# A perceiver block on one core: earlier weight sums and evacuations in the first attention chunk, another order of engines in the last stage

## The chip, the cores and the metric

The kernel runs on one core of a Trainium2 chip. The core has a matrix engine (TensorE, PE in the profile), a vector engine (VectorE, DVE), a scalar engine (ScalarE, ACT), a slower general vector engine (GpSimd, POOL), and a queue engine that issues transfers (SyncE, SP). Each engine runs its own instructions in the order in which the program lists them, and waits on semaphores for the others. The metric is the device time of one execution in microseconds (us); lower is better.

## What is computed

A block of three layers on `x` of 32 x 64 rows of 256 numbers (2048 rows): cross-attention to a context, self-attention with 16 query heads on 4 key heads, and a gated MLP whose rows and weights are rounded to a few levels.

```python
x = x + _L0_xattn_ref(_layernorm(x, axis=-1), ctx_512, L0_xattn_Wq, L0_xattn_Wkv_expand, L0_xattn_Wout)
x = x + _L0_attn_ref(_layernorm(x, axis=-1), L0_attn_Wq, L0_attn_Wk, L0_attn_Wv, L0_attn_Wo)
x = x + _L0_ffn_ref(_layernorm(x, axis=-1), L0_ffn_norm_w, L0_ffn_w_gv, L0_ffn_w_out)

# the last layer: both factors of each product are rounded
def _act_quant(a):
    scale = QB / jnp.clip(jnp.max(jnp.abs(a), axis=-1, keepdims=True), 1e-05)
    q = jnp.clip(jnp.round(a * scale), -QB, QB) / scale
def _weight_quant(w):
    s = jnp.clip(jnp.mean(jnp.abs(w)), 1e-05)
    q = jnp.clip(jnp.round(w / s), -1.0, 1.0) * s
h = _rmsnorm(x, norm_w)
gv = _bitlinear(h, w_gv)
value, gate = jnp.split(gv, 2, axis=-1)
h = value * jax.nn.silu(gate)
h = _bitlinear(h, w_out)
return residual + h
```

The mean of `abs(w)` needs all MLP weights before any of them can be rounded; the row maximum of `h` needs a whole row before it can be rounded.

## The kernel before

The 2048 rows are 16 tiles of 128 rows, in 4 chunks of 4 tiles. The program has three phases, each written out by hand for each engine: the order of an engine's work is the order of the code in its block (`@block.tensor`, `@block.vector`, `@block.scalar`, `@block.gpsimd`, `@block.sync`), and the semaphores carry every dependence between engines.

**Phase 1** is the cross-attention (to about 117 us of the span). **Phase 2** is the self-attention. A call `phase_2(c, first, more)` goes through the 16 heads of chunk `c` as 8 pairs `i`. For a pair TensorE forms the scores, VectorE takes the row maximum and subtracts it (L1135, L1137), ScalarE takes the exponential (L801), VectorE sums and divides (L1148, L1150, L1152), TensorE transposes the probabilities (L392 from `sc_sb`), ScalarE copies them out of PSUM (L813, `pT_sb`). Between these steps TensorE projects the queries of the next pair (`project_q`, two heads, banks 0 and 1 in turn; VectorE evacuates each with `evacuate_q`, L917), and `weight_v` multiplies the probabilities of two pairs by the values (L1466). ScalarE and VectorE then evacuate the high and the low part of the attention output (`evacuate_o` L710, `o_low` L1015), and `project_o` applies the output projection, head by head (six matmuls each). A product in full precision is three passes, L1218, L1219 and L1220.

The first chunk has extra work in this loop. Its values are projected while it runs (`v_front_2`, evacuated by ScalarE at L706), and so are its third and fourth key heads (`k_front_2`, evacuated by VectorE at L911). The sums of `abs(w)` over the MLP weights run on ScalarE in four slices, `sum_slices(0)` to `sum_slices(3)` (L716), one in each of the first four pairs; SP loads slice `k + 1` into the place of slice `k` once ScalarE is through with it (`load_slices`, L434).

`weight_v(c, 0, 0)` waits in TensorE's order for the four value tiles of the chunk (`p2_ve`). A later `project_q` of the first chunk, head 9, takes the PSUM bank of key head 3, and so waits for that head's evacuation (`p2_ke`).

**Phase 3** is the MLP, one tile of rows `j` at a time. TensorE forms gates and values (`gate_value(t, h)`, two halves `h`, L1510), ScalarE applies Silu (`gate`, L745), VectorE multiplies (`hidden`, L1074), takes the row maximum (`hidden_max`, L1079) and three small factors (`hidden_factors`, L1085 to L1089), GpSimd rounds (`round_half`, L542), TensorE transposes (`transpose_hidden`, L389), ScalarE evacuates (`evacuate_hiddenT`, L761), TensorE applies the second matrix (`down`, L1542), ScalarE scales (`scale_output`, L772, into one of two `ys` buffers), GpSimd adds to the rows (`add_rows`, L548), and SP stores the tile. `gate_value(t, h)` waits until `hidden(t - 1, h)` has emptied its banks.

The rows of the last chunk reach phase 3 late. After its last `project_o`, ScalarE copies the sums (`evacuate_yT`, L720), TensorE transposes them (`transpose_y`, L392), and VectorE adds them to the rows (`update_residual`, L1036), which waits for the transposes and stands in VectorE's order at tile 2 between `hidden` and `hidden_max`. `down(0)` waits for these adds. Then follow, at tiles set by `centred_at(d)`, `mlp_stats`, `centre_unit` (VectorE, L1051), `weigh_rows` (GpSimd, L552) and `unit_factors` (VectorE, L1059 to L1066) for the last pairs of tiles. `normalise_residual` and `add_residual` (GpSimd, L556, L561) prepare the residual rows of tiles 12 to 15, one piece per tile of the loop.

`scale_output(t)` waits until `add_rows(t - 2)` has read the same `ys` buffer (`p3_y`). In the last round of the loop ScalarE has `scale_output(14)` ahead of `evacuate_hiddenT(15)`.

## Time and profile before

| what | us |
|---|---|
| median of 3 runs | 505.5 (504.55 to 512.32) |
| the profiled execution, device time | 504.04 |
| its span, first to last instruction | 502.2 |
| TensorE busy | 475.7 (95%) |
| VectorE busy | 359.4 (72%) |
| ScalarE busy | 218.3 (43%) |
| GpSimd busy | 198.1 (39%) |

The busy time of an engine is its own, whatever the others do. TensorE's is modelled from pipelined matmuls. The granted clock of TensorE was 0.999 of full speed as a mean over the span. The chain of work that ended last is TensorE's for 82% of the span and VectorE's for 8%. The times of the sections below are in us from the start of the span.

### The profile page before, as it was taken

What the parts mean: (1) busy time and instruction counts of PE and PEld (TensorE: products, weight loads), DVE (VectorE), ACT (ScalarE), POOL (GpSimd) and SP (SyncE); (2) the same over time, 40 slices, a digit from 0 to 9 for tenths busy, and PEclk for the clock granted to TensorE, in tenths of its full rate; (3) what the DMA queues carried; (4) which work ended last, traced back from release to release, by engine and by line L of the source; (5) the groups of instructions that cost most, each with busy time, mean ns of one, the idle gap of its engine ahead of it and who ended that gap; (6) DMA issues with size and microseconds to landing.
All of it is one profiled execution on the core that took longest, in us unless ns stands there. A gap on an engine that the chain in (4) does not pass through costs nothing.

```text
span 502.2 us, 10118 instructions
## 1 busy us (share of the span) xinstructions
PE 475.7 (95%) x4151; PEld 358.9 (71%) x4160; DVE 359.4 (72%) x760; ACT 218.3 (43%) x336; POOL 198.1 (39%) x190
## 2 busy tenths in 40 slices
PE   8799999999879999999999999999999999977796
PEld 4576767777667787778787777778777777654454
DVE  5877787766487985458885655987556876689995
ACT  4666565640643222323232333232333323386796
POOL 4323444250000599999224000140300052237885
PEclk9999999999999999999999999999999999999999
DMA  4724233420240011111000000000000000001011
GB/s 118 210 40 151 53 103 69 139 65 1 75 157 1 8 41 52 50 43 33 1 1 1 2 1 0 1 1 1 0 1 2 1 1 0 1 10 34 28 37 64
DMA packets 21341, 20.08 MB, mean 40 GB/s; under 512 B 9136, under 2 KB 17200, under 8 KB 21296
## 3 DMA queue, kind: packets, MB, share of 16 engines
q1 hardware_dynamic: 20832, 18.98, 13.2%
q8 instruction: 33, 0.54, 0.5%
q10 hardware_dynamic: 464, 0.46, 0.4%
q14 instruction: 12, 0.10, 0.1%
HBM read 15.76 MB, written 2.10 MB: 36 GB/s over the span
## 4 chain that ended last, share of the span: by engine, by line
PE 82%; DVE 8%; issue 3%; ACT 3%; POOL 2%; DMA 1%; ACTq 0%; SPq 0%; POOLq 0%; DVEq 0%
PE psum L1218 16%; PE psum L1220 15%; PE psum L1219 15%; PE psum L392 7%; PE psum L1466 7%; PE psum L1574 7%; PE psum L1306 3%; PE psum L1284 3%; PE psum L1510 3%; PE psum L1374 2%; PE psum L1542 1%; ACT pT_sb L645 1%; DVE hid L1074 1%; DMA xres<-x 1%; PE psum L1367 1%
## 5 line engine op out<-in xcount | busy, mean ns | idle before, releaser
L1135 DVE TENSOR_REDUCE small<-psum 128x8 f32<-128x512 f32 x32 | 22.1, 690 | 66.3 <-PE psum L1574 66.3
L710 ACT CAST oT_hi<-psum 128x512 fp32r<-128x512 f32 x64 | 34.4, 589 | 67.1 <-PE psum L1466 66.9
L486 POOL TENSOR_TENSOR rstd<-veps,power 128x4 f32<-128x4 f32 (+1 forms) x11 | 13.8, 1256 | 115.7 <-DVE mv L865 115.7
L1218 PE MATMUL psum<-oT_hi,wo_hi 128*128 128x512 f32 x128 | 55.6, 434 | 0.0
L813 ACT COPY pT_sb<-psum 128x512 f32<-128x512 f32 x32 | 18.8, 588 | 79.4 <-PE psum L392 79.4
L1218 PE MATMUL psum<-hT_hi,wq_hi 128*128 128x512 f32 x128 | 51.3, 400 | 1.2 <-DVE kT L911 1.1
L917 DVE TENSOR_TENSOR qT_sb<-psum,cosq 128x512 f32<-128x512 f32 x64 | 43.8, 684 | 11.6 <-PE psum L1220 11.3
L1220 PE MATMUL psum<-oT_lo,wo_hi 128*128 128x512 f32 x128 | 50.9, 397 | 0.0
L1219 PE MATMUL psum<-oT_hi,wo_lo 128*128 128x512 f32 x128 | 50.6, 395 | 0.0
L1220 PE MATMUL psum<-hT_lo,wq_hi 128*128 128x512 f32 x128 | 50.1, 392 | 0.0
L1219 PE MATMUL psum<-hT_hi,wq_lo 128*128 128x512 f32 x128 | 50.0, 390 | 0.0
L1015 DVE TENSOR_TENSOR oT_lo<-psum,oT_hi 128x512 fp32r<-128x512 f32 x64 | 43.2, 680 | 5.6 <-ACT oT_hi L710 5.6
L392 PE MATMUL psum<-ident,sc_sb 128*128 128x128 f32 x288 | 39.6, 273 | 2.2 <-DVE sc_sb L1152 1.9
L801 ACT ACTIVATE sc_sb<-sc_sb 128x512 f32<-128x512 f32 x32 | 20.3, 633 | 47.2 <-DVE sc_sb L1137 47.2
L1574 PEld LDWEIGHTS psum<-kT,qT_sb 128*64 128x64 f32 x1024 | 32.4, 138 | 10.9 <-issue 9.8
L392 PEld LDWEIGHTS psum<-ident,sc_sb 128*128 128x128 f32 x288 | 33.6, 140 | 8.1 <-DVE sc_sb L1152 3.3
L1510 PE MATMUL psum<-wgv,uT_sb 128*128 128x512 bf16 x119 | 29.1, 379 | 10.5 <-DVE hid L1074 10.2
L1466 PE MATMUL psum<-pT_sb,v_sb 64*128 64x256 f32 x256 | 36.3, 402 | 1.2 <-ACT v_sb L706 0.8
L1574 PE MATMUL psum<-kT,qT_sb 128*64 128x64 f32 x1024 | 36.9, 225 | 0.6 <-DVE qT_sb L917 0.6
L552 POOL TENSOR_TENSOR sc_sb<-sc_sb,norm_w 128x256 f32<-128x256 f32 x16 | 12.2, 770 | 59.1 <-DVE sc_sb L1051 59.1
L1466 PEld LDWEIGHTS psum<-pT_sb,v_sb 64*128 64x128 f32 x256 | 22.2, 186 | 13.0 <-issue 11.2
L528 POOL TENSOR_SCALAR stage<-stage,winv 128x512 f32<-128x512 f32 x12 | 24.2, 2014 | 16.8 <-DVE winv L1030 16.8
(154 smaller groups left out, 1074.3 us busy)
## 6 DMA issues: line engine op xcount, KB each, us to landing
stage<-a_wq SPq DMA_DIRECT2D x8, 256.0 KB, 3.7
stage<-a_wo SPq DMA_DIRECT2D x8, 256.0 KB, 2.8
wgv<-f_wgvT SPq DMA_DIRECT2D x4, 512.0 KB, 3.9
stage<-f_wgvT SPq DMA_DIRECT2D x8, 256.0 KB, 2.6
out<-xres SPq DMA_DIRECT2D x16, 128.0 KB, 1.7
xres<-x SPq DMA_DIRECT2D x3, 512.0 KB, 5.1
kbd<-kraw SPq DMA_DIRECT2D x48, 32.0 KB, 2.2
wdown<-f_woutT SPq DMA_DIRECT2D x4, 256.0 KB, 4.2
```

The lines of the kernel that those rows point to most:

```text
L392: return nc.tensor.matmul(dst, src, idn, start=True, stop=True, is_transpose=True)
L528: nc.gpsimd.tensor_scalar(st, st, winv[:, which:which + 1], 1.0, ALU.mult, ALU.min).then_inc(s_pq, 1)
L710: nc.scalar.copy(o_rows(oT_hi, g, s, e), bank(4 + e).rearrange("p (t h q) -> p t h q", t=2, h=GH)).then_inc(p2_oh, 1)
L917: nc.vector.tensor_tensor(qT2[:, h % 2, :, :], bank(h % 2).rearrange("p (b k) -> p b k", b=CB), per_batch(cosq), ALU.mult).then_inc(p2_qe, 1)
L1015: nc.vector.tensor_tensor(o_rows(oT_lo, g, s, e), bank(4 + e).rearrange("p (t h q) -> p t h q", t=2, h=GH), f32(o_rows(oT_hi, g, s, e)), A ...
L1135: nc.vector.tensor_reduce(small[:, 4, 0:CB], ps, AX.X, ALU.max).then_inc(p2_mx, 1)
L1218: nc.tensor.matmul(dst, w_hi, m_hi, start=k == 0, stop=False)
L1219: nc.tensor.matmul(dst, w_lo, m_hi, start=False, stop=False)
L1220: return nc.tensor.matmul(dst, w_hi, m_lo, start=False, stop=k == nk - 1)
L1466: last = nc.tensor.matmul(psum[:, 4 + e, (t % 2) * 2 * P:(t % 2 + 1) * 2 * P], v_sb[rows, t, g * AD:(g + 1) * AD], pT2[rows, g % 2, t, :], ...
L1510: last = nc.tensor.matmul(bank(b), uT_sb[:, t % SLOTS, k * P:(k + 1) * P], wgv[:, k, c0:c0 + HALF], start=k == 0, stop=k == KD - 1)
L1574: last = nc.tensor.matmul(psum[e * SQ:(e + 1) * SQ, 3, b * SQ:(b + 1) * SQ], qT2[:, e, b, :], kT[:, i // 2, b * SQ:(b + 1) * SQ], start=Tr ...
```

## The change

No instruction is added or removed, but for one: the kernel issues the same work in another order, and one wait is split. In the first chunk, `sum_slices(i)` moves on ScalarE from behind the value copies to right behind the exponential; `evacuate_q(c, 5)` moves on VectorE from ahead of the sum of pair 1 to behind its division; `evacuate_k(c, 3)` moves ahead of the `o_low` pair of pair 3; and `weight_v(c, 0, s)` waits for two value tiles for `s = 0` and for four for `s = 1`, in every chunk. At the end of phase 2, the Silu table is loaded ahead of the last four evacuations, the first gates stand elsewhere among the last output projections, and `transpose_y` stands behind the gates of tile 3. In phase 3, GpSimd adds rows of tile `t - 3` in step `t` instead of `t - 2`, weighs rows ahead of that add, and has its residual pieces at other steps; VectorE centres and takes the row maxima of the late pairs ahead of the factors of the hidden tile, not behind, and the factors of unit 5 come after tile 1, not after tile 0.

```diff
@@ GpSimd
-            first_late = centred_at(UNITS - 2) + 1
+            pieces = [5, 6, 8, 9, 10, 11, 12, 13]
             for t in range(TILES):
                 if t < LAST:
                     round_half(t, 0)
                 round_half(t, 1)
-                if t >= 2:
-                    add_rows(t - 2)
-                if t == 3:
-                    inv_root(2, CHUNKS - 1, 3 * CHUNKS, n_uses=2)
                 for d in (UNITS - 2, UNITS - 1):
                     if t == centred_at(d):
                         weigh_rows(2 * d)
                         weigh_rows(2 * d + 1)
-                if 0 <= t - first_late < 2 * CT:
-                    late = (CHUNKS - 1) * CT + (t - first_late) // 2
-                    if (t - first_late) % 2 == 0:
+                if t >= 3:
+                    add_rows(t - 3)
+                if t == 3:
+                    inv_root(2, CHUNKS - 1, 3 * CHUNKS, n_uses=2)
+                if t in pieces:
+                    late = (CHUNKS - 1) * CT + pieces.index(t) // 2
+                    if pieces.index(t) % 2 == 0:
                         normalise_residual(late)
                     else:
                         add_residual(late)
+            add_rows(LAST - 2)
             add_rows(LAST - 1)
@@ ScalarE
                     nc.scalar.activation(s2_sb, s2_sb, ACT.Exp).then_inc(p2_e, 1)
+                    if first and i < CHUNKS:
+                        sum_slices(i)
...
                         v_front(c, 2 * i + 1)
-                    if first and i < CHUNKS:
-                        sum_slices(i)
...
             phase_2(CHUNKS - 1, False, False)
+            nc.scalar.preload_act_table(ACT.Silu)
             for j in range(CT):
                 evacuate_o(CHUNKS - 1, AG - 1, j // 2, j % 2)
-            nc.scalar.preload_act_table(ACT.Silu)
-            phase_3([-1, 0])
+            phase_3([-1, 0, 1])
             evacuate_yT(CHUNKS - 1)
-            gate(2, 0)
-            gate(2, 1)
             phase_3(range(2, TILES + 2))
@@ VectorE
-                    if j < TILES:
-                        hidden_factors(j)
-                    if j == 3:
-                        mlp_stats(CHUNKS - 1)
                     for d in range(LATE + 2, UNITS):
                         if j == centred_at(d):
                             centre_unit(d)
                         if j == centred_at(d) + 1:
                             unit_factors(d)
+                    if j < TILES:
+                        hidden_factors(j)
+                    if j == 3:
+                        mlp_stats(CHUNKS - 1)
...
-                    if first and i < 2:
+                    if first and i == 0:
                         evacuate_q(c, 2 * i + 3)
...
+                    if first and i == 3:
+                        evacuate_k(c, 3)
                     for b, g, s in weighted:
                         if filled:
                             o_low(b, g, s, 0)
                         o_low(b, g, s, 1)
-                    if first and i == 3:
-                        evacuate_k(c, 3)
-                    if i < PAIRS - 1 and not (first and i < 2):
+                    if i < PAIRS - 1 and not (first and i == 0):
                         evacuate_q(c, 2 * i + 3)
...
-            phase_3([0])
+            phase_3([0, 1])
             unit_factors(LATE + 1)
-            phase_3(range(1, TILES))
+            phase_3(range(2, TILES))
@@ TensorE
                 pe.wait_ge(p2_pe, c * PAIRS + 2 * g + 2)
-                if g == 0 and s == 0:
-                    pe.wait_ge(p2_ve, c * CT + CT)
+                if g == 0:
+                    pe.wait_ge(p2_ve, c * CT + 2 * s + 2)
...
                         gate_value(j + 1, 1)
+                    if j == 2:
+                        transpose_y(CHUNKS - 1)
                     if j < TILES:
                         transpose_hidden(j - 1)
...
             weight_v(c, g, 1)
+            gate_value(0, 1)
             project_o(c, h + 3)
-            gate_value(0, 1)
+            gate_value(1, 0)
+            gate_value(1, 1)
             project_o(c, h + 4)
-            gate_value(1, 0)
             project_o(c, h + 5)
-            gate_value(1, 1)
+            gate_value(2, 0)
             project_o(c, h + 6)
+            gate_value(2, 1)
             project_o(c, h + 7)
-            gate_value(2, 0)
-            gate_value(2, 1)
-            transpose_y(c)
             transpose_hidden(0)
             phase_3(range(2, TILES + 2))
```

**ScalarE, first chunk, pairs 0 and 1.** `sc_sb` is the exponential, `pT_sb` the copy of the transposed probabilities, `v_sb` the value copies, `wgv` and `wdown` the two sums of a slice. Before:

```order
L801 ACTIVATE sc_sb<-sc_sb 128x512
L813 COPY pT_sb<-psum 128x4x128
L706 COPY v_sb<-psum 128x512 x2
L716 ACTIVATE wgv,wabs<-wgv 128x1024
L716 ACTIVATE wdown,wabs<-wdown 128x512
L801 ACTIVATE sc_sb<-sc_sb 128x512
L813 COPY pT_sb<-psum 128x4x128
```

With the change (its line numbers are one higher, or three):

```order
L802 ACTIVATE sc_sb<-sc_sb 128x512
L717 ACTIVATE wgv,wabs<-wgv 128x1024
L717 ACTIVATE wdown,wabs<-wdown 128x512
L816 COPY pT_sb<-psum 128x4x128
L707 COPY v_sb<-psum 128x512 x2
L802 ACTIVATE sc_sb<-sc_sb 128x512
L717 ACTIVATE wgv,wabs<-wgv 128x1024
```

The second exponential no longer stands behind the first slice's sums; the copy of the probabilities now stands behind a slice's sums.

**VectorE, first chunk, pair 1.** `small` and `sc_sb` are the steps of the softmax, `qT_sb` the evacuated queries. Before:

```order
L1137 TENSOR_TENSOR sc_sb<-psum,small 128x512
L917 TENSOR_TENSOR qT_sb<-psum,cosq 128x512 x2
L1148 TENSOR_REDUCE small<-sc_sb 128x8
L1150 RECIPROCAL small<-small 128x8
L1152 TENSOR_TENSOR sc_sb<-sc_sb,small 128x512
```

With the change:

```order
L1136 TENSOR_TENSOR sc_sb<-psum,small 128x512
L916 TENSOR_TENSOR qT_sb<-psum,cosq 128x512
L1147 TENSOR_REDUCE small<-sc_sb 128x8
L1149 RECIPROCAL small<-small 128x8
L1151 TENSOR_TENSOR sc_sb<-sc_sb,small 128x512
L916 TENSOR_TENSOR qT_sb<-psum,cosq 128x512
```

One query evacuation of the two has moved behind the division.

**TensorE, end of the last output projections.** `wgv,uT_sb` are gate halves (four matmuls a half), `oT_*,wo_*` the last passes of head 15, `ident,sc_sb` is `transpose_y`, `ident_h,hidr` a `transpose_hidden`, `wdown,hidT` is `down(0)`. Before:

```order
L1218 MATMUL psum<-oT_hi,wo_hi 128x512
L1219 MATMUL psum<-oT_hi,wo_lo 128x512
L1220 MATMUL psum<-oT_lo,wo_hi 128x512
L1510 MATMUL psum<-wgv,uT_sb 128x512 x8
L392 MATMUL psum<-ident,sc_sb 128x128 x8
L389 MATMUL psum<-ident_h,hidr 128x128 x8
L1510 MATMUL psum<-wgv,uT_sb 128x512 x8
L389 MATMUL psum<-ident_h,hidr 128x128 x8
L1542 MATMUL psum<-wdown,hidT 128x256 x8
```

With the change:

```order
L1217 MATMUL psum<-oT_hi,wo_hi 128x512
L1218 MATMUL psum<-oT_hi,wo_lo 128x512
L1219 MATMUL psum<-oT_lo,wo_hi 128x512
L389 MATMUL psum<-ident_h,hidr 128x128 x8
L1509 MATMUL psum<-wgv,uT_sb 128x512 x8
L392 MATMUL psum<-ident,sc_sb 128x128 x8
L389 MATMUL psum<-ident_h,hidr 128x128 x8
L1541 MATMUL psum<-wdown,hidT 128x256 x8
```

The gates of tile 2 went ahead, between earlier heads, and the gates of tile 3 and one `transpose_hidden` now stand ahead of `transpose_y`.

## Rows read from the trace of the kernel before

**Rows 1.** Busy us by stretch: length, PE, PEld, DVE, ACT, POOL, clock, DMA, GB/s.

```profile
117.00:154.00 37.00, 32.33 (x289) 25.21 (x289) 22.92 (x48) 16.56 (x35) 1.45 (x2) 1.00 0.24 79
154.00:416.00 262.00, 262.00 (x2004) 207.68 (x2004) 184.43 (x382) 80.33 (x137) 99.96 (x71) 1.00 0.04 12
...
446.00:497.00 51.00, 40.08 (x320) 25.93 (x324) 46.57 (x106) 41.05 (x63) 39.58 (x53) 1.00 0.11 35
```

**Rows 2.** Timeline, first chunk, pairs 0 and 1: start, duration, engine, line, [idle before it <- releaser].

```profile
121.32 0.63 ACT L801 ACTIVATE sc_sb<-sc_sb 128x512 f32<-128x512 f32 x1 [4.18 <-DVE sc_sb L1137]
...
126.97 1.08 ACT L716 ACTIVATE wgv<-wgv 128x1024 f32<-128x1024 f32 x1
127.34 0.69 DVE L1137 TENSOR_TENSOR sc_sb<-psum,small 128x512 f32<-128x512 f32 x1
128.35 0.69 DVE L917 TENSOR_TENSOR qT_sb<-psum,cosq 128x512 f32<-128x512 f32 x1 [0.31 <-PE psum L1220]
128.63 0.64 ACT L801 ACTIVATE sc_sb<-sc_sb 128x512 f32<-128x512 f32 x1
130.32 0.67 DVE L1148 TENSOR_REDUCE small<-sc_sb 128x8 f32<-128x512 f32 x1
130.64 0.39 PE L1220 MATMUL psum<-wkv_lo,hT_hi 128*128 128x512 f32 x1
132.01 0.65 PE L392 MATMUL psum<-ident,sc_sb 128*128 128x128 f32 x4 [0.98 <-DVE sc_sb L1152]
132.42 0.48 PE L1218 MATMUL psum<-wkv_hi,hT_hi 128*128 128x512 f32 x1
134.83 1.13 PE L1466 MATMUL psum<-pT_sb,v_sb 64*128 64x256 f32 x8 [0.77 <-ACT v_sb L706]
```

**Rows 3.** Timeline, first chunk, pair 3.

```profile
148.25 1.28 DVE L1015 TENSOR_TENSOR oT_lo<-psum,oT_hi 128x512 fp32r<-128x512 f32 x2
149.45 0.68 DVE L911 TENSOR_TENSOR kT<-psum,cosk 128x512 f32<-128x512 f32 x1
150.18 0.50 PE L1218 MATMUL psum<-hT_hi,wq_hi 128*128 128x512 f32 x1 [1.14 <-DVE kT L911]
```

**Rows 4.** DMA issues by line: queue, count, KB each, median us from issue to landing.

```profile
wdown<-f_woutT SPq DMA_DIRECT2D x4, 256.0 KB, 4.2
```

**Rows 5.** Timeline, last output projections and first gates.

```profile
425.63 1.08 ACT L710 CAST oT_hi<-psum 128x512 fp32r<-128x512 f32 x2 [2.10 <-PE psum L1466]
...
429.58 0.51 PE L1218 MATMUL psum<-oT_hi,wo_hi 128*128 128x512 f32 x1
430.32 1.29 DVE L1015 TENSOR_TENSOR oT_lo<-psum,oT_hi 128x512 fp32r<-128x512 f32 x2 [2.78 <-ACT oT_hi L710]
430.79 1.28 ACT L830 ACT_TABLE_LOAD   x1
432.81 1.41 DVE L1074 SCALAR_TENSOR_TENSOR hid<-psum,rowx,silu 128x512 f32<-128x512 f32 x2 [1.20 <-ACT silu L745]
439.65 1.90 PE L1510 MATMUL psum<-wgv,uT_sb 128*128 128x512 bf16 x8
441.39 1.04 PE L392 MATMUL psum<-ident,sc_sb 128*128 128x128 f32 x8
442.26 0.61 PE L389 MATMUL psum<-ident_h,hidr 128*128 128x128 f16 x8
442.98 1.40 DVE L1036 TENSOR_TENSOR xres<-xres,psum 128x256 f32<-128x256 f32 x4
```

**Rows 6.** VectorE's waits from 428 to 502 us: total us, times, longest.

```profile
DVE hid L1074 <- ACT silu L745: 3.0, 4, 1.2
...
DVE rowx L1059 <- POOL sc_sb L552: 1.2, 4, 0.4
```

**Rows 7.** Timeline, end of the program.

```profile
496.08 0.69 POOL L542 TENSOR_SCALAR hidr<-hid,rowf 128x512 f32<-128x512 f32 x1 [0.47 <-DVE rowf L1088]
496.81 1.01 ACT L772 ACTIVATE ys<-psum,rowf 128x256 f32<-128x256 f32 x2
```

## Prediction, made before the changed kernel was run

> **What bounds the kernel now.** I read the busy time by stretch first, then the timeline where an engine idles. From 154 to 416 us TensorE is busy for the whole 262.00 us [rows 1]: nothing that the change does there can show, and a start that comes earlier is carried through unchanged. There are two other places. In the first attention chunk (117 to 154 us) TensorE works 32.33 of 37.00 us, so at most 4.7 us can be had there. In the MLP stage (446 to 497 us) VectorE works 46.57 of 51.00 us and TensorE 40.08 [rows 1]: VectorE sets the pace, with 4.4 us to be had. The view of waits says for what VectorE waits there and just before: 3.0 us for Silu in four waits, 1.2 us for GpSimd's weighed rows in four [rows 6].
>
> **First chunk, pair 1.** The exponential began at 128.63, right behind the sums of a slice that had begun at 126.97; its input was ready at 127.34 + 0.69 = 128.03. With the sums moved it starts 0.6 earlier and ends at about 128.7. VectorE evacuates the one query left ahead of it from 128.35 to 128.35 + 0.69 = 129.04, and then sums. From the start of the sum to TensorE's transposes were 132.01 - 130.32 = 1.69 us, so these could start at 130.7. TensorE's last matmul ahead of them ends at 130.64 + 0.39 = 131.03 whatever VectorE does, so they start then: the 0.98 us of waiting is gone. What is late next is the second query, evacuated behind the division from 130.7 to 131.4; the value projection behind the transposes waits for its bank. The transposes hold TensorE for 132.42 - 132.01 = 0.41, to 131.44, so it starts at about 131.45, where it was 132.42: **1.0 us**. Behind it stood 0.77 us of waiting for the last value copy ahead of the value product at 134.83. The product now needs the first two copies alone, made in pair 0: **0.8 us** more. The second half of the wait, for all four tiles, falls a pair later, when both are long copied. All of these are [rows 2].
>
> **First chunk, pair 3.** Head 9's projection waited 1.14 us for key head 3, which VectorE evacuated at 149.45 behind two `o_low`. Put ahead of them it runs from 148.25 to 148.93, and TensorE follows 0.05 later, as at 150.18 against 150.13: at 148.98, **1.2 us** earlier. The two `o_low` now end at 148.93 + 1.28 = 150.2 [rows 3]; their reader comes behind head 9, which takes about 1.5 us (below), at 150.5, so they are just hidden, with 0.3 to spare. If they were not, that is the loss.
>
> **Sum of the first chunk: -3.0.** Bounds: the two waits alone that surely go, 0.77 and 1.14, give -1.9 [rows 2, 3]; all of the idle time in the stretch gives -4.7 [rows 1]. Three waits with a named cause make up 2.9 of it, so I take -3.0. The moved slice sums cost nothing if they lie in ScalarE's wait for the transposes: 1.66 us (126.97 to 128.63) behind an exponential that ends at 121.95, 128.7 and so on, ahead of copies that wait for transposes [rows 2]: between 121.95 and the first value copies, and between 128.7 and 131.7 in pair 1.
>
> **End of phase 2.** The table load of 1.28 us leaves the place between the last evacuation and the first Silu (430.79) [rows 5]. At its new place ScalarE has idled 2.10 us for TensorE, ahead of 425.63, so the load is hidden there; uncovered it would cost its 1.28. So the first `hidden` can start when VectorE ends its `o_low`, 430.32 + 1.29 = 431.6, not at 432.81. This 1.2 us is not on the path, because VectorE soon meets `update_residual`, which waits for `transpose_y`. In front of that, TensorE had from 429.58 to 441.39 five heads and five gate halves, 11.8 us. It still has those ten. It has in addition one `transpose_hidden`, 0.6, and the two gate halves of tile 3, which take as long as those of tile 2: 441.39 - 439.65 = 1.74 (so a head is some (11.8 - 5 x 0.87) / 5 = 1.5). And the first half of tile 1's gates comes right behind one gate half and one head, at 429.58 + 0.9 + 1.5 = 432.0, and must wait for the first `hidden` half, 431.6 + 0.7, and a semaphore: about 0.4. So `transpose_y` begins at about 441.4 + 0.6 + 1.7 + 0.4 = 444.1; I take 444.0, as modelled ends overlap. It takes 1.04, and `update_residual` starts at 445.0, where it was 442.98 [rows 5]: **+2.0 us**. VectorE has then no other work: tile 2's last gate half ends one head ahead of the last head's end, at 441.8 - 1.5 = 440.3, Silu and `hidden` take 0.7 each, to 441.7; so it idles for about 3.2 us, and `down(0)`, the row maximum of tile 2 and the gates of tile 4 are all behind that add. Bounds: the difference in VectorE's work done elsewhere cannot bring it below 0 (TensorE would have to do 2.3 us of work in no time), nor above the whole wait, 3.2.
>
> **MLP stage.** VectorE does the same instructions in another order. What can go are its waits for the weighed rows, 1.2 us in all [rows 6]: GpSimd weighed them behind an `add_rows` that waited for ScalarE, and now does it straight behind the rounding, and one whole tile of VectorE's work lies between. I take **-1.2**; the bounds are 0 and, with the two later Silu waits of the four gone too (3.0 less 1.2 and less about 1.1 of the first two), -1.9 [rows 6]. Moving the factors behind the centring delays the rounding of two tiles by some 1.4 us; each has a tile of VectorE's time, about 3 us (51.00 us for some 15 tiles and the row work [rows 1]), until the buffer is wanted again, so I cost it at nothing; without that cover it is 1.4 us a time. An add one tile later costs nothing until the last tiles. There `scale_output(14)` needs the add of tile 12, which now comes behind the last rounding, 496.08 + 0.69 + 0.7 = 497.5, where the second of the two scalings ran from about 497.3 [rows 7], and the last evacuation stands behind it: **+0.2**.
>
> **Sum:** -3.0 + 2.0 - 1.2 + 0.2 = -2.0, against this execution's own 504.04: 502.0. That execution lay 0.5 us below the fastest of the three runs and 1.5 below their median; between the two I add 0.9, and predict **502.9**.
>
> **A rule against it.** The granted clock is 1.00, the upper of its two levels (2.4 GHz), in every stretch of rows 1, though TensorE works only 40.08 of 51.00 us in the MLP stage. The change adds a spell there: TensorE waits for `update_residual`, then for tile 3, then for tile 4, in waits of 1 to 2 us each. If the clock fell to 1.2 GHz for two tiles, TensorE's work in them (40.08 / 15 = 2.7 us a tile, an estimate from rows 1) would double: +5.4, and 502.9 would be 508.3. The rows speak against it, since no wait grows beyond what this stage has already. The Trainium skill, "TensorE: Matmul & The Clock Gate", section "HAM oscillation — how this bites in real kernels", says that a kernel whose bursts of matmuls are split by long waits falls back to the low clock at each of them; by it the sum would be the second figure, if these waits were long enough.
>
> **The rivals.**
> 1. The waits for weighed rows come back: VectorE reaches the maxima earlier too and meets GpSimd in its rounding. Then the -1.2 is not had: 504.1. For it: GpSimd is busy 39.58 of 51.00 us [rows 1].
> 2. `update_residual` starts no later than before: the 1.2 us by which the first `hidden` comes earlier let TensorE close up between its gates and heads, and the +2.0 is 0: 500.9. Against it: the added 2.3 us of work stand in TensorE's order, which idled for next to nothing there.
> 3. The slices land too late, and it ends slower than before. ScalarE ends slice 0's sums at 121.32 + 0.63 + 1.66 = 123.6; SP then issues two loads, and the last lands 4.2 us after its issue [rows 2, 4], at about 128.2, ahead of the 128.7 at which it is wanted. The probability copy of pair 1 stands behind these sums and could start at 131.03 + 0.65 = 131.7; so the sums must start by 130.0, and from a landing later than 6.0 us after the issue (124.0) every microsecond is lost. From 8.0 us the gain of 2.0 is gone; at 10 us the time is 502.9 + 4.0 = 506.9. Nothing else loads then.
> 4. The clock, as above: 508.3.
>
> **Chances.** The forecast 0.52, rival 1 0.18, rival 2 0.20, rival 3 0.04, rival 4 0.06. A measurement of this kernel can tell about 2% (10 us) from no change. No case reaches 2% either way: faster 0.02, the same 0.96, slower 0.02, which leaves room for an unnamed one. The range takes in rivals 1 and 2 with another microsecond for the bounds of the first chunk and for the spread of the three runs: 499.9 to 505.6; rivals 3 and 4 lie outside.
>
> **What would show it.** In the changed profile: the transposes of pair 1 with no wait before them, the value product behind them without one for the copies, head 9 at about 3 us less than 150.18, and no idle TensorE from there to 413; then a new wait of about 3 us of `update_residual` for TensorE's transposes, and no wait of VectorE for GpSimd's weighed rows. If VectorE shows no such wait, the forecast of +2.0 is wrong and the time lower. If the probability copies of the first chunk wait behind slice sums, rival 3 is at work.

## The result, and the profile after

| | before | after |
|---|---|---|
| median of the runs compared (lowest to highest), us | 507.64 (504.55 to 512.32) | 500.44 (499.26 to 500.84) |
| ratio, 95% interval | | 0.9865, 0.9825 to 0.9906 |
| profiled execution: time, span, us | 504.04, 502.2 | 500.36, 498.6 |
| mean granted clock of that execution | 0.999 | 0.997 |

The forecast was 502.9 in 499.9 to 505.6: the median lies inside, 2.5 us below the forecast. Two things differ from the prediction and must be kept apart. The profiled span is 3.6 us shorter, where 2.0 were forecast; and the medians differ by 7.2 us, twice as much. (The median of before is now that of four runs; the prediction had three of them, with 505.5.)

I compare the two traces at marks that the change does not touch, so that each term of the sum can be read by itself. The first mark is VectorE's subtraction of pair 1 (127.34 in [rows 2]); the next is head 9 (150.18 in [rows 3]). Timeline of the changed kernel in the first chunk (start, duration, engine, line, work, idle time and its releaser):

```profile
127.88 0.69 DVE L1136 TENSOR_TENSOR sc_sb<-psum,small 128x512 f32<-128x512 f32 x1
...
131.41 0.60 PE L392 MATMUL psum<-ident,sc_sb 128*128 128x128 f32 x4
...
133.37 1.13 PE L1465 MATMUL psum<-pT_sb,v_sb 64*128 64x256 f32 x8
...
146.94 0.66 PE L392 MATMUL psum<-ident,sc_sb 128*128 128x128 f32 x4 [0.96 <-DVE sc_sb L1151]
147.54 0.50 PE L1217 MATMUL psum<-hT_hi,wq_hi 128*128 128x512 f32 x1
```

The transposes of pair 1, the value product and head 9 have lost their waits of 0.98, 0.77 and 1.14 us [rows 2, 3]. Phase 1, which the change does not touch, happened to be 127.88 - 127.34 = 0.54 longer in this execution; head 9 is 2.64 earlier all the same, so the first chunk gave 3.18.

For the later marks the kernel before needs four rows more (VectorE: `hidden` of tiles 4 and 9, the centring between them, the last `finish`):

```profile
451.08 1.40 DVE L1074 SCALAR_TENSOR_TENSOR hid<-psum,rowx,silu 128x512 f32<-128x512 f32 x2
...
454.30 1.49 DVE L1051 TENSOR_SCALAR sc_sb<-xres,mv,rstd 128x256 f32<-128x256 f32 x2
...
473.63 1.40 DVE L1074 SCALAR_TENSOR_TENSOR hid<-psum,rowx,silu 128x512 f32<-128x512 f32 x2
...
499.54 0.48 DVE L1103 SCALAR_TENSOR_TENSOR xres<-psum,rowf,xres 128x256 f32<-128x256 f32 x1 [1.06 <-PE psum L1542]
```

The same marks in the changed kernel:

```profile
442.12 1.41 DVE L1035 TENSOR_TENSOR xres<-xres,psum 128x256 f32<-128x256 f32 x4 [2.99 <-PE psum L392]
...
450.34 1.40 DVE L1073 SCALAR_TENSOR_TENSOR hid<-psum,rowx,silu 128x512 f32<-128x512 f32 x2
...
452.90 0.72 DVE L1050 TENSOR_SCALAR sc_sb<-xres,mv,rstd 128x256 f32<-128x256 f32 x2
...
459.02 1.41 DVE L1073 SCALAR_TENSOR_TENSOR hid<-psum,rowx,silu 128x512 f32<-128x512 f32 x2 [0.80 <-ACT silu L746]
...
469.81 1.40 DVE L1073 SCALAR_TENSOR_TENSOR hid<-psum,rowx,silu 128x512 f32<-128x512 f32 x2
...
495.95 0.48 DVE L1102 SCALAR_TENSOR_TENSOR xres<-psum,rowf,xres 128x256 f32<-128x256 f32 x1 [1.29 <-PE psum L1541]
```

| stretch | forecast | measured | from the rows |
|---|---|---|---|
| phase 1 (not changed) | 0 | +0.54 | 127.88 - 127.34 |
| first chunk | -3.0 | -3.18 | 147.54 - 150.18 - 0.54 |
| end of phase 2, to tile 4 | +2.0 | +1.90 | 450.34 - 451.08 + 2.64 |
| MLP, tile 4 to tile 9 | -1.2 | -3.08 | 19.47 - 22.55 |
| tile 9 to the end | +0.2 | +0.23 | 26.14 - 25.91 |
| sum | -2.0 | -3.59 | -4.13 without phase 1 |

Three terms came out as forecast. The MLP term is 1.9 us larger; it holds a loss too, the 0.80 us for which tile 6 waits for Silu. The last term has the cause that it was given: in a kernel shown below, in which the add of tile 12 stands ahead of the last rounding again, tile 9 to the end takes 25.92 us, as before. The waits of VectorE from 424 to 499 us (total, times, longest) show that the 1.2 us for GpSimd's weighed rows in [rows 6] are gone, and that the forecast wait for TensorE's transposes is there with 3.0:

```profile
DVE xres L1035 <- PE psum L392: 3.0, 1, 3.0
DVE hid L1073 <- ACT silu L746: 2.8, 4, 1.3
```

### The profile page after: what moved, and what is told of

Its sections match the earlier page's. It is cut to its first block, busy times and chain, and to the rows that moved or that the text cites. A ratio compares the mean times of both kernels' runs of the same rounds, so it can differ in the third digit from the quotient of the medians.

```text
span 498.6 us, 10127 instructions
## 1 busy us (share of the span) xinstructions
PE 477.9 (96%) x4160; PEld 359.6 (72%) x4160; DVE 357.0 (72%) x760; ACT 218.0 (44%) x336; POOL 197.6 (40%) x190
## 4 chain that ended last, share of the span: by engine, by line
PE 84%; DVE 9%; issue 2%; ACT 2%; POOL 1%; DMA 1%; ACTq 0%; POOLq 0%; DVEq 0%
PE psum L1217 17%; PE psum L1219 15%; PE psum L1218 15%; PE psum L392 8%; PE psum L1465 7%; PE psum L1575 7%; PE psum L1509 4%; PE psum L1305 3%; PE psum L1283 3%; PE psum L1373 2%; DVE hid L1073 2%; ACT pT_sb L646 1%; PE psum L1541 1%; PE psum L389 1%; DVE rowf L1078 1%
## 5 line engine op out<-in xcount | busy, mean ns | idle before, releaser
L1509 PE MATMUL psum<-wgv,uT_sb 128*128 128x512 bf16 x128 | 31.4, 386 | 5.2 <-DVE hid L1073 5.2
L542 POOL TENSOR_SCALAR hidr<-hid,rowf 128x512 f32<-128x512 f32 x31 | 21.1, 692 | 25.3 <-DVE rowf L1087 19.2
```

Of the source, the lines that this page charges most:

```text
L1509: last = nc.tensor.matmul(bank(b), uT_sb[:, t % SLOTS, k * P:(k + 1) * P], wgv[:, k, c0:c0 + HALF], start=k == 0, stop=k == KD - 1)
```

## What made the MLP term larger: the orders, one at a time

The runs below are compared by their profiled executions, mark against mark, with the drift of phase 1 taken off; the median of all runs of each kernel stands beside them. Each kernel is the one named with the edit shown; the edits are shortened, some to words.

**The change in two halves.** First the first chunk's edits alone, then all the others alone.

```diff
 # kernel before, ScalarE / VectorE / TensorE of the first chunk (in words)
+  sum_slices(i) behind the exponential
+  evacuate_q(c, 5) behind the division;  evacuate_k(c, 3) ahead of o_low
+  weight_v(c, 0, s) waits for 2 * s + 2 value tiles
```

> The kernel before with the edits of the first attention chunk alone (slice sums behind the exponential, one query later, key head 3 ahead of the two o_low, the value product's wait in halves). If the terms of the sum stand each by themselves, TensorE's head 9 comes 3.2 us earlier behind the end of phase 1, all of it reaches the end, and the span is 3.0 to 3.2 us shorter than the 502.2 of before: 499.1. A rival: part of the gain is had only together with the tail's edits (VectorE or ScalarE were ahead there anyway); then it is less than 2.5.

> The kernel before with the edits of the tail alone (end of phase 2, the order of the row work in the MLP stage, GpSimd's adds), the first attention chunk as before. By the shifts between the two traces: update_residual +1.8 behind its old place, the MLP stage -3.1, the end +0.2: span 1.1 us shorter than before, 501.1. By the prediction's own terms (+2.0, -1.2, +0.2): 1.0 us longer, 503.2.

With the first chunk's edits, the same two marks (subtraction of pair 1 at 127.46, second half of the value product at the end of phase 2 at 425.47, where it was 428.52) give -3.05 - 0.12 = -3.17. The end does not show it in this execution, for a reason told below (the clock): span 502.4, median of twelve runs 502.01 us. In the seven of the twelve with a granted clock of 0.999 or more the spans are 498.8 to 500.3, median 499.9, against 502.8 for the runs of before at that clock: -2.9, as expected. With the tail's edits alone, VectorE's rows are these:

```profile
455.26 1.40 DVE L1073 SCALAR_TENSOR_TENSOR hid<-psum,rowx,silu 128x512 f32<-128x512 f32 x2
...
473.91 1.40 DVE L1073 SCALAR_TENSOR_TENSOR hid<-psum,rowx,silu 128x512 f32<-128x512 f32 x2
...
500.05 0.48 DVE L1102 SCALAR_TENSOR_TENSOR xres<-psum,rowf,xres 128x256 f32<-128x256 f32 x1 [1.29 <-PE psum L1541]
```

The end is 0.51 later than before's 499.54, with 2.24 us of drift in phase 1 (the clock fell there, 20 to 24 us): -1.7. The prediction's own terms, which make the tail 1.0 us longer, are out. The other reading, -1.1, has the 0.80 us wait of the changed kernel in it and would be -1.9 without; the wait is not in this execution. Tile 4 to tile 9 takes 18.65 us, 3.9 less than before. At a clock of 0.999 or more its spans are 500.4 to 501.1 (three of the seven runs; the median of all seven is 502.99 us), 2.0 under before's 502.8. The halves add up: -3.17 and -1.73 make -4.90, and the changed kernel's -4.13 is -4.93 without the 0.80 us. Neither needs the other.

**VectorE's order undone, then GpSimd's.** The first run has the edit below; the second leaves VectorE as it is in the changed kernel and puts back GpSimd's whole order of before.

```diff
 # changed kernel, VectorE phase_3
+  hidden_factors(j); mlp_stats       # here, as before
   centre_unit(d); unit_factors(d)
-  hidden_factors(j); mlp_stats
```

> The changed kernel, but VectorE makes the hidden factors ahead of the centring and of the unit factors, as the kernel before does. Theory 1 (VectorE's centring runs at half its speed while GpSimd rounds): GpSimd rounds during both centrings, each pair takes 1.46 us instead of 0.73, and the span is 1.5 us longer than the changed kernel's 498.6: 500.1. Theory 2 (the centring is slow for another reason, such as the place in the stage): pairs and span do not change. Against both, an earlier rounding could bring weighed rows earlier; these show no wait in the changed kernel, so nothing is to be had.

> The changed kernel, but GpSimd's order in the MLP stage is that of before (the add of tile t-2 ahead of weighing the rows). Theory 1 (as the prediction costed it): the add waits for ScalarE again, the weighed rows come later, VectorE waits for them at both pairs of maxima, and the span is 1.0 to 2.0 us longer than the changed kernel's 498.6. Theory 2 (VectorE's new order alone took those waits away): no wait for weighed rows, no change of the span. Either way the last tile comes 0.2 us earlier, since the add of tile 12 stands ahead of the last rounding again.

Tile 4 to tile 9 in the four combinations, us:

| | GpSimd's order of before | GpSimd's new order |
|---|---|---|
| VectorE's order of before | 22.55 | 19.93 |
| VectorE's new order | 23.11 | 18.65 (changed kernel: 19.47 with the 0.80 us wait) |

VectorE's new order is worth 1.3 us, but only with GpSimd's, and loses 0.6 without it; GpSimd's is worth 2.6 alone and 4.5 with VectorE's. In the first run the span is only 0.4 longer than the changed kernel's (499.6 with 0.57 of drift), where 1.5 were expected, since the 0.80 us wait is not in it; the median of six runs is 501.31 us. In the second, theory 1 was right and far too small: expected +1 to +2 us, measured +4.9 at the end (501.81 - 495.95, less 0.93 of drift), of which 1.4 come behind tile 9, where the clock fell. The median of twelve runs is 506.09 us and the ratio to before 0.9971 (0.9939 to 1.0004), where the changed kernel has 0.9865. The waits of VectorE with GpSimd's order of before under VectorE's new one, and the first pair's rows (GpSimd's add waits for ScalarE, the two weighings stand behind it, the maxima behind these):

```profile
DVE rowx L1057 <- POOL sc_sb L552: 2.9, 4, 1.3
DVE sc_sb L1049 <- POOL rstd L486: 0.6, 1, 0.6
```

```profile
457.74 0.73 POOL L548 TENSOR_TENSOR xres<-xres,ys 128x256 f32<-128x256 f32 x1 [0.90 <-ACT ys L772]
458.43 1.41 POOL L552 TENSOR_TENSOR sc_sb<-sc_sb,norm_w 128x256 f32<-128x256 f32 x2
...
459.19 0.42 DVE L1057 TENSOR_REDUCE rowx<-sc_sb 128x1 f32<-128x256 f32 x1 [1.12 <-POOL sc_sb L552]
```

VectorE asks for the weighed rows some 0.5 us sooner, since the factors stand behind them now, and GpSimd starts to weigh later, since its rounding waits for factors that come behind the centring; so the late rows cost 2.9 us of waiting instead of 1.2. (The last 0.2 us of the expectation, at the end, do not show: a fall of the clock at 474 to 480 costs more there.)

**Why the same instruction got shorter.** In the run with VectorE's old order the theory was right in kind and half in size: pairs of 1.03 us, not 1.46. The lengths of the single centring instructions in the MLP stage tell why (count; shortest, median, longest in ns): before, the changed kernel, and VectorE's old order with GpSimd's new one.

```profile
L1051 DVE TENSOR_SCALAR sc_sb<-xres,mv,rstd x4: 731/786/810, 454.3 to 467.8; 128x256 f32<-128x256 f32 x4
```

```profile
L1050 DVE TENSOR_SCALAR sc_sb<-xres,mv,rstd x4: 403/404/406, 452.9 to 465.0; 128x256 f32<-128x256 f32 x4
```

```profile
L1050 DVE TENSOR_SCALAR sc_sb<-xres,mv,rstd x4: 405/557/710, 454.0 to 465.8; 128x256 f32<-128x256 f32 x4
```

In the kernel before, GpSimd is at work already when each pair starts, rounding beside the first pair and adding rows beside the second, and all four centrings are long:

```profile
454.25 1.39 POOL L542 TENSOR_SCALAR hidr<-hid,rowf 128x512 f32<-128x512 f32 x2
...
467.00 0.73 POOL L548 TENSOR_TENSOR xres<-xres,ys 128x256 f32<-128x256 f32 x1 [1.49 <-ACT ys L772]
```

With VectorE's old order and GpSimd's new one GpSimd starts to round 0.07 us behind the first centring of a pair: the first is short, the second long. In the changed kernel GpSimd idles beside the first pair, and beside the second its add ends 0.23 us behind the start: all are 404 ns. To make GpSimd's work the only difference, I gave it a pass that nothing waits for.

```diff
 # changed kernel, GpSimd, ahead of round_half(t, 0) for the two t behind which VectorE centres
+  pool.wait_ge(p3_hm, t + 1)
+  nc.gpsimd.tensor_scalar(pT_sb[:, 0, :], pT_sb[:, 0, :], 1.0, 0.0, ALU.mult, ALU.add)...
```

> The changed kernel with one pass of GpSimd more, over 128x1024 values that nobody uses, started at the end of the row maximum of the two tiles behind which VectorE centres a pair of tiles, so that GpSimd works during both centrings. Nothing else waits for it: GpSimd's next work, the rounding, needs factors that come behind the centring. Theory 1 (centring is slowed by a working GpSimd): each pair takes about 1.46 us instead of 0.73, and the span is 0.75 us longer (the second pair; the first is taken up by the 0.80 us for which the next tile waits for Silu) to 1.5 us longer than 498.6. Theory 2 (GpSimd's work does not touch VectorE): pairs stay at 0.73, span unchanged.

```profile
L1058 DVE TENSOR_SCALAR sc_sb<-xres,mv,rstd x4: 405/770/1136, 452.5 to 464.6; 128x256 f32<-128x256 f32 x4
```

```profile
452.50 1.46 DVE L1058 TENSOR_SCALAR sc_sb<-xres,mv,rstd 128x256 f32<-128x256 f32 x2
452.68 1.13 POOL L547 TENSOR_SCALAR pT_sb<-pT_sb 128x1024 f32<-128x1024 f32 x1 [0.92 <-DVE rowf L1086]
```

The pairs take 1.46 and 1.45 us, and the end, 496.29 with 0.43 us less of phase 1, is 0.77 later than in the changed kernel: the expected 0.75. The median of six runs is 501.24 us. The first pair's loss is taken up by the wait for Silu, the second's is not. The longest centring, 1136 ns, is as long as GpSimd's pass, and the pair ends 0.15 us behind that pass (453.96 and 453.81); the first centring of the kernel before, 0.79 us from 454.30, ends 0.15 behind the first rounding, 0.69 us from 454.25. So a centring that meets a running pass of GpSimd is held until that one ends, rather than slowed by a fixed factor. Not every instruction of VectorE is: the row maxima take 1.22 us beside a working GpSimd as beside an idle one. The Trainium skill, "SBUF — State Buffer", section "🔬 SBUF: two separate sides", says that GpSimd shares a pair of ports with those instructions of VectorE that run in a two-port mode or have two inputs in SBUF, that whichever instruction starts first has the pair to its end, and that the other is blocked; the 405, 1136 and 1.13 agree with it. That the centring runs in such a mode no run here shows.

## The first chunk: which edit did it

Two runs have the first chunk's edits in the kernel before, each without one of them: the first leaves the slice sums in their old place, the second keeps the second query ahead of the sum of pair 1.

> The kernel before with the edits of the first chunk but one: the slice sums stay where they were (behind the value copies); one query later, key head 3 ahead, value product's wait in halves. As the prediction put it, the exponential of pair 1 then waits behind the sums again (128.63 in the trace of before), TensorE's transposes of pair 1 wait about 0.98 us as before and the 1.0 us of the first term is not had; the second query comes later besides, which can cost up to 0.3. Head 9 then comes 1.7 to 2.0 us earlier behind the row maximum of pair 1 than before, where all four edits gave 3.16. Rival: the order of VectorE alone did it, and it is 3.0.

> The kernel before with the edits of the first chunk but one: VectorE still evacuates two queries ahead of the sum of pair 1; slice sums moved, key head 3 ahead, value product's wait in halves. The exponential ends at about 128.7, but VectorE is done with the second query only at about 129.7 and the transposes can start 1.69 us later, at 131.4, where TensorE is ready at 131.03: about 0.6 us of the first term's 1.0 are had, and head 9 comes 2.6 us earlier (3.16 with all four).

By the two marks, all four edits give 3.17 us; without the moved sums 2.83 (427.09 - 428.52, drift 1.40); with the second query kept ahead of the sum 1.99 (426.67 - 428.52, drift 0.14). Both expectations were wrong the same way: the query's move carries the first term, and the slice sums' move is worth 0.3; the 1.99 are the other two terms, 0.8 and 1.2. (In whole spans the 0.3 can't be told from the spread: at a clock of 0.999 or more they are 499.0 to 499.7 without the moved sums and 498.8 to 500.3 with all four edits. The medians are 503.14 us in eight runs and 502.70 in three.) The rows without the moved sums:

```profile
129.74 0.69 DVE L917 TENSOR_TENSOR qT_sb<-psum,cosq 128x512 f32<-128x512 f32 x1 [0.31 <-PE psum L1220]
...
130.69 0.69 DVE L1148 TENSOR_REDUCE small<-sc_sb 128x8 f32<-128x512 f32 x1 [0.26 <-ACT sc_sb L801]
...
132.26 0.68 DVE L917 TENSOR_TENSOR qT_sb<-psum,cosq 128x512 f32<-128x512 f32 x1
132.40 0.66 PE L392 MATMUL psum<-ident,sc_sb 128*128 128x128 f32 x4
133.00 0.50 PE L1218 MATMUL psum<-wkv_hi,hT_hi 128*128 128x512 f32 x1
```

and with the query kept:

```profile
129.86 0.69 DVE L917 TENSOR_TENSOR qT_sb<-psum,cosq 128x512 f32<-128x512 f32 x1 [0.69 <-PE psum L1220]
130.47 0.68 DVE L1148 TENSOR_REDUCE small<-sc_sb 128x8 f32<-128x512 f32 x1
...
132.16 0.66 PE L392 MATMUL psum<-ident,sc_sb 128*128 128x128 f32 x4 [0.98 <-DVE sc_sb L1152]
```

VectorE's second query waits 0.69 us for its projection, so the sum stands behind TensorE, not behind the exponential; an exponential that comes 0.6 earlier changes nothing there. With the query gone, VectorE waits only 0.26 for an exponential that still stands behind the slice sums, and TensorE's transposes do not wait at all. What is late then is the query behind the division: it is evacuated to 132.94, and the value projection behind the transposes starts at 133.00, which less 1.40 of drift is 0.35 later than with all four edits (131.79 less 0.54). That is the 0.3.

## The end of phase 2, and a kernel that beats both

```diff
 # changed kernel, TensorE
   transpose_hidden(0)
+  transpose_y(c)                   # ahead of tile 3's gates, not behind them
   phase_3(range(2, TILES + 2))     # and without its transpose_y at j == 2
```

> The changed kernel with TensorE's transpose_y behind transpose_hidden(0), ahead of the two gate halves of tile 3, where it was before the change in respect of these. If the late transposes are what costs the 1.8 us at the end of phase 2, update_residual starts 1.3 to 1.7 us earlier (at about 440.6 where it was 442.12), VectorE's wait for TensorE shrinks from 3.0 to about 1.5, and the span is about 1.3 us shorter than the changed kernel's 498.6: 497.3; if the granted clock no longer falls for tile 5, another 0.8. Rival: VectorE meets the gates of tile 3 instead, which come 1.0 us later now, and the gain is under 0.5.

```profile
439.32 1.09 PE L392 MATMUL psum<-ident,sc_sb 128*128 128x128 f32 x8 [0.64 <-ACT sc_sb L721]
...
440.45 1.42 DVE L1035 TENSOR_TENSOR xres<-xres,psum 128x256 f32<-128x256 f32 x4 [2.12 <-PE psum L392]
```

`update_residual` comes 0.85 earlier (442.12 - 440.45, less 0.82 of drift), and so does the end (median of six runs 499.81 us): less than the 1.3 expected, since the transposes now wait 0.64 us for ScalarE's copy of what they turn, which tile 3's gates had covered. The wait that is left, 2.1 us, has room for work that VectorE does anyway:

```diff
 # as above, and VectorE phase_3, j == 2
+  hidden_max(j); hidden_factors(j)
   update_residual(CHUNKS - 1)
-  hidden_max(j); hidden_factors(j)
 # GpSimd: add_rows(12) ahead of round_half(15, 1)
```

> The changed kernel with the transposes behind transpose_hidden(0) as in the run e5_turn_early, with VectorE's row maximum and factors of tile 2 ahead of update_residual instead of behind it, and with GpSimd's add of tile 12 ahead of the last rounding. In e5_turn_early VectorE still waits 2.1 us for the transposes; the maximum and the factors (1.22 + 0.5) fill 1.5 to 1.7 of these. Expected against the changed kernel: -0.85 (measured in e5_turn_early) - 1.5 - 0.2 = -2.5 us, a span of 496.1 where phase 1 is as long. Rival: the next thing is late, the Silu of tile 3 (its gates come behind the transposes now), and at most half of the 1.5 is had.

```profile
439.72 1.22 DVE L1080 TENSOR_REDUCE rowf<-hid 128x1 f32<-128x1024 f32 x1
...
441.81 1.41 DVE L1037 TENSOR_TENSOR xres<-xres,psum 128x256 f32<-128x256 f32 x4 [0.37 <-PE psum L392]
...
443.40 1.61 DVE L1075 SCALAR_TENSOR_TENSOR hid<-psum,rowx,silu 128x512 f32<-128x512 f32 x2 [0.17 <-ACT silu L748]
```

The wait is down to 0.37, the next one, for Silu, is 0.17. The end is 493.48, 3.0 us ahead of the changed kernel's with phase 1 as long, where 2.5 were expected; the 0.80 us wait for Silu has gone too, and without it the gain is 2.2. Six runs: median 497.81 us (497.53 to 498.49), ratio to before 0.9806, 0.9771 to 0.9841; five of the six have a clock of 0.999 or more.

## The clock

Of the 59 runs of the kernel before that stand beside these experiments, seven have a granted clock of 0.999 or more, with spans of 502.3 to 503.5; 21 lie at 0.995 to 0.998 (median span 504.2), 14 at 0.991 to 0.994 (505.8) and 17 at 0.990 or less (507.8, up to 510.7). The profiled execution of before, at 0.999, was one of the few at the full clock. The run with the first chunk's edits alone, whose last stage is that of before, shows a fall. TensorE:

```profile
458.85 2.51 PE L1510 MATMUL psum<-wgv,uT_sb 128*128 128x512 bf16 x8 [2.11 <-DVE hid L1074]
...
473.11 3.10 PE L1510 MATMUL psum<-wgv,uT_sb 128*128 128x512 bf16 x8 [2.84 <-DVE hid L1074]
```

and by stretch (length, PE, PEld, DVE, ACT, POOL, clock, DMA, GB/s):

```profile
456.00:460.00 4.00, 1.89 (x13) 1.00 (x12) 3.58 (x8) 1.61 (x4) 3.94 (x6) 1.00 0.19 64
460.00:464.00 4.00, 4.00 (x23) 2.55 (x22) 3.55 (x7) 3.20 (x6) 1.36 (x2) 0.58 0.00 1
```

Behind a wait of 2.11 us the clock is 0.58 for some 4 us (1.00 and 0.5 are the levels of 2.4 and 1.2 GHz), eight gate matmuls take 2.51 us, not 1.89, and VectorE then waits for Silu. Behind the wait of 2.84 it fell again (0.70 from 472 to 476). From tile 4 to the end this run takes 3.3 us longer than the profiled execution of before, which is the whole gain of its first chunk. The changed kernel's own fall, in the stretch in which tile 6 waits 0.80 us:

```profile
452.00:454.00 2.00, 2.00 (x9) 0.83 (x7) 1.97 (x7) 0.74 (x2) 0.17 (x2) 0.54 0.00 0
454.00:456.00 2.00, 2.00 (x18) 1.66 (x16) 1.95 (x4) 0.64 (x1) 2.00 (x4) 0.61 0.02 4
```

TensorE had waited 1.15, 1.03 and 2.06 us ahead of it, and the gates of tile 5 then took 2.69 us, not 1.89:

```profile
443.68 1.03 PE L1541 MATMUL psum<-wdown,hidT 128*128 128x256 bf16 x8 [1.15 <-DVE xres L1035]
445.96 1.89 PE L1509 MATMUL psum<-wgv,uT_sb 128*128 128x512 bf16 x8 [1.03 <-DVE hid L1073]
...
451.22 2.69 PE L1509 MATMUL psum<-wgv,uT_sb 128*128 128x512 bf16 x8 [2.06 <-DVE hid L1073]
```

Two runs put work into such waits.

```diff
 # TensorE phase_3, ahead of gate_value(j + 1, 0); changed kernel: j == 4; kernel before: j in (4, 6, 9)
+  pe.wait_ge(p3_qe, ...)
+  for _ in range(7):
+      nc.tensor.matmul(bank(6), uT_sb[:, 0, 0:P], wgv[:, 0, 0:HALF], start=True, stop=True)
```

> The changed kernel with seven matmuls more on TensorE, into a bank that is free, ahead of the gates of tile 5, where it waited 2.06 us for VectorE; their results are not used. Theory (the fall of the granted clock at 452 us follows from TensorE's waits of 1.15, 1.03 and 2.06 us, and costs the 0.80 us for which tile 6 waits for Silu): the clock stays at 1.00 from 450 to 458, the 0.80 us are gone, and the span is 0.8 us shorter than 498.6. Rival: the clock falls all the same, or stays and the time does not change, because VectorE has other work until then.

> The kernel before with seven matmuls more on TensorE, into a free bank, ahead of the gates of tiles 5, 7 and 10, where TensorE waited 2.16, 2.32 and 1.90 us for VectorE; their results are not used. It tests where the spread of the runs of before comes from (spans of 502.8 at a granted clock of 0.999 to 510.7 at 0.982). Theory: the clock falls behind these waits in most runs, and the fall is on the path; filled, the runs stand near 502.8 in span, median 504.5 to 505.5 us instead of about 507, at a clock of 0.995 or more. Rival: the falls come elsewhere or all the same, and median and spread stay as they are.

In the changed kernel, filled, the 0.80 us are gone: tile 6 comes 0.84 earlier, the end 0.68 (495.84 with 0.57 of drift). But that does not show what was expected: in this execution the clock had fallen ahead of the filling already, behind the wait of 1.03, where VectorE had other work and nothing was lost; and the median of six runs, 500.19 us (499.30 to 501.30), can't be told from the changed kernel's 500.44.

```profile
446.54 3.40 PE L1509 MATMUL psum<-wgv,uT_sb 128*128 128x512 bf16 x8 [1.03 <-DVE hid L1073]
...
451.10 1.67 PE L1550 MATMUL psum<-wgv,uT_sb 128*128 128x512 bf16 x7
452.61 1.89 PE L1509 MATMUL psum<-wgv,uT_sb 128*128 128x512 bf16 x8
```

So a fall costs by where it lands, and where it lands differs between executions of like kernels; what decides that, the runs leave open. The kernel before, filled, has a median of 504.3 us (504.03 to 505.77, twelve runs; ratio 0.9956, 0.9938 to 0.9975), and eight of its twelve runs have a clock of 0.999 or more, with spans of 502.2 to 502.8. That is as expected: with useless work in three waits the kernel before is 2.5 us faster in the median (506.83 in the 24 runs beside it, 504.18 to 509.60), and its spread is 1.7 us, not 5.4. The Trainium skill, "TensorE: Matmul & The Clock Gate", section "HAM oscillation — how this bites in real kernels", describes such a pattern: bursts of matmuls split by waits, there for transfers, fall back to the low clock. These runs agree in kind, at waits of 1 to 3 us, and by them the clock falls in some executions only: in the profiled one of before it stayed at 1.00 behind waits of 2.16, 2.32 and 1.90 us.

## Why the prediction was right, and where it was not

- **First chunk, -3.0: -3.18.** The size is right, the working half so. Pair 3's 1.2 and the value product's 0.8 are as put. Of the 1.0 of pair 1 the prediction made the exponential's earlier start one cause; the runs show that the one query less ahead of the sum carries it, and the sums 0.3. The prediction's own rows say as much: unmoved, the exponential ends at 128.63 + 0.64 = 129.27, 0.23 behind the one query (129.04), and the transposes could still start at 130.96, ahead of 131.03. The two `o_low` in pair 3 were hidden, as forecast.
- **End of phase 2, +2.0: +1.9.** `update_residual` was taken to start at 445.0 in before's count; it started at 442.12 + 2.64 = 444.8. VectorE idled 2.99, forecast 3.2. Rival 2 is out.
- **MLP stage, -1.2: -3.1 (-3.9 without the fall of the clock).** This is the step that failed: "VectorE does the same instructions in another order. What can go are its waits for the weighed rows". The waits did go, and rival 1 is out. But the measured -3.1 lies outside the bounds that the prediction gave this term, 0 and -1.9, because the same instructions did not keep their lengths: the pairs of centrings went from 1.49 and 1.46 us to 0.72 and 0.73, since GpSimd no longer holds them, which is 1.5 of the missing 2.7. The rest, 1.2, lies in the small steps. What follows each of the four row maxima does not need it now and starts 1.14 us behind the maximum's start, not 1.25: 0.5 in all. The last of the first pair's unit factors (L1066) took 0.55 us beside GpSimd's rounding and takes 0.21 now: 0.3. The remaining 0.4 I read as the gaps between the other small steps; no run takes those apart. The later rounding, costed at nothing, did cost nothing: no wait for it shows.
- **End, +0.2: +0.23.** As put, and with the cause that was named.
- **Rival 4, the clock.** It was priced at 5.4 us for two tiles and 0.06; it came, in the size of 0.8. What I missed was that it lived in the kernel before. The last step, "between the two I add 0.9", took the offset of the median from the profiled execution as noise that both kernels share. It was for the most part the falls behind TensorE's waits, since filling three of these took 2.5 us off the median: before's median lies 3.6 us above its profiled execution, which had none (507.64, 504.04), the changed kernel's 0.1 above one that had its fall in it (500.44, 500.36). With 3.6 of span that makes the 7.2 us.
- **Rival 3, late slices.** No probability copy waits behind slice sums; the landing was in time.
- **The number.** The 2.5 us by which the median lies below the forecast are 1.6 of the sum (502.0 against 500.36) and 0.8 of the offset. That it still lies inside the range is in part luck: the range was drawn for rivals 1 and 2 and a microsecond of spread, and neither of the two errors was among its reasons.

## What to carry to other kernels

Read the length of an instruction at each place where it runs, beside what the neighbouring engine does then: the same centring took 404 ns or up to 1136, and no view of waits shows it. Two orders that hand work to each other are costed together: here one alone was a loss of 0.6 us and the other two thirds of the 3.9 that both gave. Look at the granted clock of every run before taking a profiled execution as the typical one, and where an engine waits for another, put that engine's own next work into the wait first.

## What the runs showed that I had not expected

- A VectorE instruction over 128x256 fp32 values in SBUF with two column scalars takes 404 ns while GpSimd idles, and up to 1136 ns beside a GpSimd pass of 1.13 us; it ends 0.15 us behind that pass.
- TensorE's granted clock drops to about 0.55 for some 4 us behind waits of 2.05 to 2.84 us, and in three executions behind one of 1.03 that followed one of 1.15, but not behind every such wait: like kernels keep 1.00 behind waits of up to 2.48. A mean clock of 0.99 over this program goes with 5 us more of span (502.8 to 507.8).
